# Second attention: value products of the last queries, persistent values and the mask of a half's last block

## The edit

It has four parts, all in the second attention. The 4-query value product of a half's last block takes all 128 rows of the value block and of the exponentials instead of the first 4, and comes after both heads' main products instead of between them; VectorE sets that value block to zero once, at the start. The product that added the persistent values to the first value block is gone, and GpSimd copies them into the block once VectorE has copied the projection. In a half's last block of the scores with keys on the rows, one mask product 136 columns wide stands for one of 128 and one of 4. The value products of both heads are now issued by one function.

```diff
@@ class Ring
+    def count(self):
+        return self.c if self.i is None or isinstance(self.i, int) else (self.i - 1) * self.per + self.c
...
@@ prep
-                nc.gpsimd.affine_select(out=maskk[:], in_=maskk[:], compare_op=ALU.is_ge, fill=NEG, base=0,
-                                        pattern=[[1, P]], channel_multiplier=-1)
+                for a, width in ((0, P), (P + NPM, NPM)):
+                    nc.gpsimd.affine_select(out=maskk[:, a:a + width], in_=maskk[:, a:a + width], compare_op=ALU.is_ge, fill=NEG,
+                                            base=0, pattern=[[1, width]], channel_multiplier=-1)
...
+                    nc.vector.memset(v[p][:, NI, :, :], 0.0)
@@ proj_v
                     last = nc.tensor.matmul(s[:, t * P:(t + 1) * P], hb[p][:, t * P:(t + 1) * P], w[p][:, 2, :],
-                                            start=True, stop=(t > 0))
-                    if t == 0:
-
-                        nc.tensor.matmul(s[:, 0:P], k["ident"][0:NPM, :],
-                                         pmv[:, bass.ds(n % NP1 * 2, 2), :].rearrange("q h x -> q (h x)"), start=False, stop=True)
+                                            start=True, stop=True)
@@ scores_t
-                if diag:
+                if diag and j != LAST_OF[c]:
                     cut = NPM if j == TC * c else 0
                     last = nc.tensor.matmul(s[:, 0:P - cut], idb[:], maskk[:, cut:P], start=False, stop=True)
                 if j == LAST_OF[c]:
                     at, keys = slice((c + 1) * CH - NPM, (c + 1) * CH), slice((j + 1) * P, (j + 2) * P)
-                    nc.tensor.matmul(s[:, n_q:n_q + NPM], kHH[p][h][:, keys], q1[p][h][:, at], start=True, stop=False)
+
+                    nc.tensor.matmul(s[:, n_q:n_q + NPM], kHH[p][h][:, keys], q1[p][h][:, at], start=False, stop=False)
                     nc.tensor.matmul(s[:, n_q:n_q + NPM], kL1[p][h][:, keys], q2[p][h][:, at], start=False, stop=False)
-                    last = nc.tensor.matmul(s[:, n_q:n_q + NPM], idb[:], maskk[:, 0:NPM], start=False, stop=True)
+
+                    last = nc.tensor.matmul(s[:, 0:n_q + NPM], idb[:], maskk[:], start=False, stop=True)
@@ pv
-            def pv(n, p, h, m, use):
+            def pv(n, p, m, uses):
                 c, j, qs = span(m)
-                pe.wait_ge(st_free, use + 1)
+                if m == 0:
+                    pe.wait_ge(vpm_done, n + 1)
...
-                last = nc.tensor.matmul(po[c][rows(h), qs], v[p][:, j, h, :], e_of[:, 0:n_q], start=(j == 0), stop=not tail,
-                                        skip_group_check=True)
+                for h in range(2):
+                    pe.wait_ge(st_free, uses[m, h] + 1)
+                    last = nc.tensor.matmul(po[c][rows(h), qs], v[p][:, j, h, :], e_of[:, h, 0:n_q], start=(j == 0), stop=not tail,
+                                            skip_group_check=True)
+                    if not tail:
+                        last.then_inc(pv_done, 1)
                 if tail:
-                    last = nc.tensor.matmul(po[c][rows(h), CH - NPM:CH], v[p][0:NPM, j + 1, h, :], e_of[0:NPM, n_q:n_q + NPM],
-                                            start=False, stop=True, skip_group_check=True)
-                last.then_inc(pv_done, 1)
+
+                    for h in range(2):
+                        nc.tensor.matmul(po[c][rows(h), CH - NPM:CH], v[p][:, j + 1, h, :], e_of[:, h, n_q:n_q + NPM],
+                                         start=False, stop=True, skip_group_check=True).then_inc(pv_done, 1)
@@ GpSimd
+            def pm_values(n, p):
+
+                pool.wait_ge(sin_done, n + 1)
+                pool.wait_ge(sa_free, sar.count())
+                nc.gpsimd.tensor_copy(v[p][0:NPM, 0, :, :], pmv[:, bass.ds(n % NP1 * 2, 2), :]).then_inc(vpm_done, 1)
...
                 if n is not None:
+                    pm_values(n, p)
+                    pool.wait_ge(vpm_done, n + 1)
                     low_k(n, p)
```

More of the change, by code:

```diff
@@ L779, in turn @@
             self.i = None
+    def count(self):
+        return self.c if self.i is None or isinstance(self.i, int) else (self.i - 1) * self.per + self.c
     def next(self):
-        c = self.c
+        use, r = self.count(), self.c % 2
         self.c += 1
-        return (c if self.i is None or isinstance(self.i, int) else (self.i - 1) * self.per + c), c % 2
+        return use, r
 def attention1(nc, d, k, hT, x_tok):
@@ L870, in attention1 @@
         rec, ones, oT = two("recip", [P, CH]), sb("ones", [P, HD1]), two("oT", [P, CH])
-        idb, maskq, maskk = sb("ident_bf", [P, P], BF16), sb("mask_qk", [P, P], BF16), sb("mask_kq", [P, P], BF16)
+        idb, maskq, maskk = sb("ident_bf", [P, P], BF16), sb("mask_qk", [P, P], BF16), sb("mask_kq", [P, P + 2 * NPM], BF16)
         sa, stp, po = pt("scores", [P, S]), pt("scoresT", [P, CH]), pt("outT", [P, CH])
@@ L880, in attention1 @@
         ln_done, rec_done, oT_done, pm_done = sem("ln_done"), sem("rec_done"), sem("oT_done"), sem("pm_done")
-        max_done = sem("max_done")
+        vpm_done = sem("vpm_done")
         sin_k_done = sem("sin_k_done")
@@ L1093, in pv @@
                 n_q = qs.stop - qs.start
-                e_of = (esum[c] if j == 0 else e[RANK[m] % EB])[:, h, :]
+                e_of = esum[c] if j == 0 else e[RANK[m] % EB]
                 tail = j == LAST_OF[c]
-                last = nc.tensor.matmul(po[c][rows(h), qs], v[p][:, j, h, :], e_of[:, 0:n_q], start=(j == 0), stop=not tail,
-                                        skip_group_check=True)
+                for h in range(2):
[4 more added lines that the diff above has]
+                        last.then_inc(pv_done, 1)
                 if tail:
-                    last = nc.tensor.matmul(po[c][rows(h), CH - NPM:CH], v[p][0:NPM, j + 1, h, :], e_of[0:NPM, n_q:n_q + NPM],
-                                            start=False, stop=True, skip_group_check=True)
-                last.then_inc(pv_done, 1)
+                    for h in range(2):
+                        nc.tensor.matmul(po[c][rows(h), CH - NPM:CH], v[p][:, j + 1, h, :], e_of[:, h, n_q:n_q + NPM],
+                                         start=False, stop=True, skip_group_check=True).then_inc(pv_done, 1)
             def sums(n, c):
@@ L1138, in body @@
                         max_turn(n, 0)
-                    for h in range(2):
-                        if before is not None and m >= 2:
-                            pv(before, 1 - p, h, m - 2, uses[m - 2, h])
+                    if before is not None and m >= 2:
+                        pv(before, 1 - p, m - 2, uses)
                     if n is not None and m == TURN_AT[1]:
```

## What the kernel has to compute

```python
def _L1_attn_ref(x, norm_weight, w_qkv, w_out, persist_mem):
    h = rms_norm(x, norm_weight)
    q, k, v = split(h @ w_qkv.T)              # (b, 16, 1024, 64) each
    q, k = apply_rope(q), apply_rope(k)
    pm = broadcast(persist_mem)               # (b, 16, 4, 64), serves as keys and as values
    k = concatenate([pm, k], axis=2)
    v = concatenate([pm, v], axis=2)
    scores = einsum('bhid,bhjd->bhij', q, k) * scale
    causal = j <= i + (kv_len - n)            # kv_len - n is 4
    attn = softmax(where(causal, scores, min))
    out = einsum('bhij,bhjd->bhid', attn, v)
    return merge_heads(out) @ w_out.T
```

## Baseline

| | before |
|---|---|
| median of the runs | 2941.35 us |
| profiled execution, its own time | 2938.65 us |
| profiled execution, span | 2936.8 us |
| PE busy over the span | 2639.7 us (90%) |
| DVE busy | 2151.1 us (73%) |
| ACT busy | 1624.3 us (55%) |
| POOL busy | 403.0 us (14%) |
| in the stretch 1400 to 1600 us: PE, DVE, ACT, POOL busy | 198.71, 169.51, 101.11, 33.07 us of 200 |
| granted PE clock in that stretch | 1.00 |

### Profiler output for the unedited kernel

The page is one execution under the profiler, slowest core; times in us unless marked ns, Lnnn a source line. Parts: engine busy times, 40 slices in busy tenths (PEclk is TensorE's granted clock), DMA queues, the critical chain, the costliest instruction groups (busy, mean ns, idle before and its releaser), DMA issues. The chain is left out here.

```text
span 2936.8 us, 46802 instructions
## 1 busy us (share of the span) xinstructions
PE 2639.7 (90%) x14848; PEld 1491.7 (51%) x14848; DVE 2151.1 (73%) x3562; ACT 1624.3 (55%) x2716; POOL 403.0 (14%) x511
## 2 busy tenths in 40 slices
PE   4888888888668499999999999999999969999998
PEld 2111111112555255555555555555555538888888
DVE  6999999997685788888888888888888742222232
ACT  2899999998222144554455545445544534444443
POOL 0000000000332221222122112212211100000000
PEclk7899999999789789999999999999999989999999
DMA  5311111100000100000000000000000010000000
GB/s 159 88 33 33 32 26 22 32 16 2 8 6 3 42 21 21 19 11 20 20 10 20 20 20 10 20 20 10 20 20 20 1 65 4 4 5 5 5 4 8
DMA packets 37991, 66.48 MB, mean 23 GB/s; under 512 B 4957, under 2 KB 22502, under 8 KB 37386
## 3 DMA queue, kind: packets, MB, share of 16 engines
q1 hardware_dynamic: 37898, 65.24, 7.9%
HBM read 37.70 MB, written 10.49 MB: 16 GB/s over the span
## 5 line engine op out<-in xcount | busy, mean ns | idle before, releaser
L357 DVE TENSOR_REDUCE s_neg_max<-s_scores 128x1 f32<-128x1024 f32 x512 | 598.1, 1214 | 37.7 <-PE s_scores L298 30.5
L382 ACT ACTIVATE s_exps<-s_scores,s_neg_max 128x1024 f32<-128x1024 f32 x512 | 568.3, 1112 | 59.7 <-DVE s_neg_max L357 56.4
L1190 ACT ACTIVATE s_exps<-s_scoresT 128x512 f32<-128x512 f32 (+3 forms) x640 | 279.8, 468 | 291.1 <-PE s_scoresT L1079 132.6
L1278 DVE TENSOR_REDUCE s_max<-s_scores 128x1 f32<-128x132 f32 (+7 forms) x512 | 369.9, 752 | 67.9 <-PE s_scores L1049 63.1
L298 PE MATMUL s_scores<-s_q_stack,s_k_stack 96*128 96x512 bf16 x1024 | 315.2, 395 | 85.3 <-ACT s_exps L382 50.0
L1318 DVE TENSOR_TENSOR s_exp_sum<-s_exp_sum,s_exps 128x1024 f32<-128x1024 f32 (+4 forms) x384 | 345.3, 899 | 14.6 <-PE s_outT L1096 7.9
L1075 PE MATMUL s_scoresT<-s_q,s_kHH 128*128 128x512 f32 (+3 forms) x768 | 330.7, 431 | 2.7 <-ACT s_exps L1190 1.6
L1563 ACT ACTIVATE s_hT<-s_ps_h,s_b 128x512 f32<-128x512 f32 x288 | 192.7, 688 | 221.8 <-PE s_ps_h L1496 221.1
L312 PE MATMUL s_post_acc<-s_exps,s_v_scaled 128*32 128x512 f32 x2048 | 277.2, 615 | 22.5 <-ACT post L372 21.8
L1650 DVE SCALAR_TENSOR_TENSOR s_acc<-s_ps_o,s_gates,s_acc 128x128 f32<-128x128 f32 x256 | 72.1, 344 | 301.1 <-PE s_ps_o L1509 301.1
L1096 PE MATMUL s_outT<-s_exps,s_v 128*64 128x512 f32 (+3 forms) x1280 | 284.2, 489 | 0.0
(11 more groups left out here) (196 smaller groups left out, 4048.4 us busy)
## 6 DMA issues: line engine op xcount, KB each, us to landing
s_h_batch<-hT SPq DMA_DIRECT2D x32, 512.0 KB, 3.3
s_q_stack<-q_parts SPq DMA_DIRECT2D x48, 192.0 KB
s_k_stack<-k_parts SPq DMA_DIRECT2D x48, 192.0 KB
s_w<-qkv_wT SPq DMA_DIRECT2D x32, 192.0 KB, 2.3
k_parts<-s_qk_parts SPq DMA_DIRECT2D x40, 128.0 KB, 2.4
q_parts<-s_qk_parts SPq DMA_DIRECT2D x24, 128.0 KB, 2.4
s_w<-w1T SPq DMA_DIRECT2D x1, 2304.0 KB, 9.0
s_w<-w2T SPq DMA_DIRECT2D x1, 2304.0 KB
```

The lines of the kernel that those rows point to most:

```text
L357: nc.vector.tensor_reduce(nm[:, u % RING, h:h + 1], ps[n % RING][:], AX, ALU.max, negate=True).then_inc(max_ready, 1)
L382: nc.scalar.activation(e[:, u % RING, h, :], ps[n % RING][:], ACT.Exp, bias=nm[:, u % RING, h:h + 1], accum_out=den[:, u % RING, h:h + 1]) ...
L1190: nc.scalar.activation(out[:, 0:n_q], stp[r][:, 0:n_q], ACT.Exp, scale=SCALE).then_inc(st_free, 1)
L1278: last = nc.vector.tensor_reduce(dst, src, AX, ALU.max)
```

## On the chip

The edit saved 1.3% of the run time.

| | before | after |
|---|---|---|
| median of the runs | 2940.58 us (4 runs) | 2900.31 us (4 runs, 2894.79 to 2904.69) |
| ratio, 95% interval | | 0.987 (0.9853 to 0.9886) |
| profiled execution, its own time | 2938.65 us | 2898.47 us |
| profiled execution, span | 2936.8 us | 2896.1 us |
| PE busy over the span | 2639.7 us | 2567.1 us |

A full turn of the kernel before takes 42.60 us, and not the about 41.5 us named ahead of the change. The time fell by 40.3 us, the span by 40.7 us. TensorE's busy time fell by 2639.7 - 2567.1 = 72.6 us. So a good part of what TensorE was spared did not reach the end, and that is the question of this study.

The account below looks back on a forecast made before the run. The prediction took TensorE to bound the second attention. Value products (23 us), persistent values (15 us) and mask (5 us) made 43 us; with a little taken off for waits it gave 2900 us, range 2888 to 2922 us.

Parts of the forecast that it names:

- the three sources: In the second attention: value products 23 us, persistent values 15 us and mask 5 us, together 43 us saved.
- TensorE bounds the stage, and what it is spared comes off nearly whole.: Second attention, 1400 to 1600 us: TensorE busy 198.71 of 200 us, so time spared there should shorten the run nearly equally.
- VectorE has about 6 us to spare in a turn.: Second attention: VectorE was said to have about 6 us spare in a turn that shortens by 1.3 us.
- The four passes of the 4-query products still cost up to 0.10 us each; the block saves 0.36 us; 23 us.: Value products, a half's last block: tails 0.40 us, total from 1.14 to 0.78 us; 23 us over 64 blocks.
- The 0.38 us counted for the four main passes: Value products, a half's last block: four 132-column passes should last 0.45 us, some 0.07 us overlapped, so 0.38 us.
- The dear part is evidently the change between 4 rows and 128.: Value products, a half's last block: the costly part was said to be this change, avoided by new order and full rows.
- The persistent values' product costs 0.47 us; 15 us.: Value projection: the product holds TensorE 0.41 us, counted as 0.47 us with part of a switch; 15 us over 32 pairs.
- The mask saves 5 us.: Mask of the scores: the 4-column product takes 0.04 us from start to start; 128 of them are 5 us.
- The strongest way to a slower kernel: Each turn's first value product waits 2 us for GpSimd's copy: 64 us over 32 turns, 2962 us; chance of slower 0.03.

## Review

### Why the time came out as predicted, and the sum did not

The prediction was 2900 us (2888 to 2922), and the kernel took 2900.31 us, from 2940.58 us before. The direction, the three sources and the size of the total were right. That the number fits so closely is luck: two steps of the sum were off in opposite directions and cancelled, and against the 7 us that the persistent values gave beyond the sum stand 9 us lost in a stage that the change doesn't touch.

The main cause of the gain: the second attention is bound by TensorE (busy for 198.71 of 200 us before), and products on 4 of the array's 128 rows, set between products on 128, cost it far more than their columns. For the value products most of that price is not the short product's own. In a half's last block the two heads' value products, each on 64 of the array's columns, run side by side unless a product on 4 rows stands between them. These products fell from 1.14 to 0.44 us, and the projection of the values, without the persistent values' product, from 2.59 to 1.98 us. Each alone, put into the kernel before, gave about half of the whole: with the value products changed alone it took 2918.5 us (ratio 0.9931, a turn 41.88 instead of 42.60 us), with GpSimd's copy in place of the persistent values' product alone 2916.56 us (ratio 0.9922, turn 41.92 us). The remaining 0.15 us of the turn's 1.55 us is the size of one of its two shortened mask blocks; the mask was not run alone.

- *TensorE bounds the stage, and what it is spared comes off nearly whole.* This is the step that failed. TensorE's busy time fell by 72.6 us and the time by 40.3 us. In every turn 0.73 us went into a new wait at the transpose of the second head's maxima. From the last scores to that transpose it takes 1.84 us with or without the change: VectorE reduces 1024 columns in 1.23 us and joins two maxima in 0.16 us, and TensorE can't start the transpose sooner. The value products of the second half stand in just that gap, so their 0.70 us were lost whole. A busy share of 99% did not say that less work would mean less time at this point; the work happened to fill a gap that another chain sets.
- *VectorE has about 6 us to spare in a turn.* True as a load and of no use for this question. With the last reduction cut to half of its columns the kernel after took 2875.76 us and the turn fell by 0.54 us, the same as the wait; with VectorE's product of keys and sines, which stands earlier in the turn, cut from 1.23 to 0.16 us, it took 2897.32 us and the turn did not move (41.05 and 41.04 us). What counted was the latency of one chain behind the last scores.
- *The four passes of the 4-query products still cost up to 0.10 us each; the block saves 0.36 us; 23 us.* The saving was half of what it should be. The four passes hold TensorE for 0.16 us together, and the block saved 0.70 us, 45 us in 64 blocks. The 0.38 us counted for the four main passes was too much as well: they take 0.28 us when the short ones follow on the same rows. Half of the 45 us was lost at the transpose, and the 22 us left are close to the 23 us predicted; that is the luck.
- "The dear part is evidently the change between 4 rows and 128." Right that the 4 rows bring the price on, but the change itself is the smaller part of it. With the 4-query products on all rows and left between the heads the turn was 41.89 us, against 41.88 us with the new order. With these products on 4 rows but behind both heads the block took 0.59 us, where one head alone had taken 0.57 us with them in between: both heads' main passes then start within 0.02 us of each other, and not 0.57 us apart. So 0.55 of the 0.70 us is the lost running side by side, and 0.15 us is the 4 rows behind both heads. Four main passes of 132 columns hold TensorE for 0.28 us when passes on 128 rows follow and for 0.38 us when passes on 4 rows do. The Trainium skill, TensorEngine Tiling (Array Packing), section Key Properties, says that changing the tiling mode drains TensorE; the 0.10 us fits that. How the array goes about the change, and why the second head's passes wait behind a product on 4 rows, no run here shows.
- *The persistent values' product costs 0.47 us; 15 us.* It was 0.61 us from start to start, so too little had been put down for what it costs the passes around it. Alone it made the turn 0.68 us shorter, 22 us in 32 turns: half as much again as counted. The other 0.07 us came off between two score products later in the turn.
- *The mask saves 5 us.* It spared 0.15 us for two heads, twice a turn, 10 us of TensorE's time. Half of it was eaten: PE's wait for VectorE's shuffle of the keys' projection, right behind one of the two blocks, grew from 0.25 to 0.40 us.
- The strongest way to a slower kernel was a wait for GpSimd's copy. It did not come about: the copy takes 0.28 us, GpSimd then waits 4.74 us for its next work, and no product waited for it.

In sum: 43 us were counted as spared, with little taken off. In truth 2.31 us a turn were spared, 74 us, of which 1.55 us a turn, 50 us, shortened the turns; from the first to the last rows of maxima the attention took 1327.0 us before and 1278.2 us after. A further 9 us were given back in the experts' stage, which the change doesn't touch. It took 514.8 us from its first activation to the end before and 523.6 us after. The granted clock differs: a mean under 1.00 means that part of a stretch ran at the lower of its two levels, 1.2 and not 2.4 GHz. That stage before, then after, and of after a stretch with a dip (us, busy time of PE, PEld, DVE, ACT, POOL, granted clock, share of DMA, GB/s):

```profile
2422.00:2936.80 514.80, 491.82 (x3341) 444.62 (x3340) 142.93 (x591) 223.20 (x330) 17.68 (x29) 0.99 0.02 5
2372.50:2896.10 523.60, 498.10 (x3342) 448.90 (x3340) 143.01 (x591) 223.36 (x330) 17.73 (x29) 0.97 0.02 5
2650.00:2750.00 100.00, 93.83 (x614) 84.20 (x614) 24.24 (x98) 43.38 (x64) 2.40 (x4) 0.95 0.01 4
```

The same stage took 511.9 to 518.9 us at a granted clock of 0.98 or 0.99 in the five runs with parts of the change, with the 4-query products on 4 rows behind both heads, and with the short maximum, and 521.9 us at 0.97 in the one with the short sine product. The clock also varies between runs of one kernel: runs of the kernel before had spans from 2934.4 us, at a mean granted clock of 0.959, to 2944.2 us, at 0.955. Whether the new timing of the attention makes these dips more frequent, no run here tells; I leave it open. Had that stage taken as long as before, the time would have been about 2892 us, and the prediction 8 us too high.

### What to carry to other kernels

When a matmul has a short contraction and stands among full ones, put zeros in and use all rows, or let another engine do it. Here one on 4 rows cost 0.61 us amid the projection, 0.70 us a block where it parted two heads' products that otherwise run side by side, and 0.15 us more than on all rows where it stood behind both. Before counting what a busy engine is spared, look for the places where it meets a chain of other engines: measure from the last instruction that feeds the chain to the first that needs its result, and if that distance is already what the chain takes, work removed in between is worth nothing. A total that comes out right is no proof of its terms; compare busy time with elapsed time first.

### What the runs showed of the hardware

- Float32 value products of two heads, each on 128 rows and 64 columns of the array, start within 0.02 us of each other and run side by side, also when short products on 128 rows are issued between them. With a product on 4 rows between them the second head's started 0.57 us behind the first's, and the block took 1.14 instead of 0.44 us.
- Two passes on 4 rows, those of one head, held TensorE for 0.20 us, and four, those of both heads, for 0.21 us; four passes of 4 columns on 128 rows held it for 0.16 us, though each of their weight loads is recorded with 0.137 us: the loads overlap.
- Four main passes of 132 columns took 0.38 us to the next product with 4-row passes behind them, and 0.28 us with 128-row passes behind them.
